# Edge products and sums of a graph layer in rounds of three units

## The chip, the cores and the metric

The kernel runs on one core of a Trainium2 chip. Its time is the device time of one execution in microseconds (us). Five engines work side by side, each through its own list of instructions in order: TensorE (PE: matrix products; its weight loads are shown apart as PEld), VectorE (DVE), ScalarE (ACT), GpSimd (POOL), and SyncE (SP), which issues all the transfers here. They wait for one another on semaphores.

## The reference

One layer of a graph network on 128 graphs of 64 nodes with 128 features. For every ordered pair of nodes (i, j) of a graph an edge network is evaluated, its results are summed over j with the weights of the adjacency (diagonal removed), and a node network adds its result to the node:

```python
edge_feat = concat(ei, ej)                      # (b, 64, 64, 256)
h = edge_feat @ We1 + be1
h = (h - mean(h)) * rsqrt(var(h) + 1e-5) * ge + bge
edge_out = gelu(h) @ We2 + be2                  # exact gelu
messages = einsum('bij,bijd->bid', adjacency * (1 - eye), edge_out)
node_input = concat(slots, messages)            # the same kind of network, with its own weights
return slots + mlp(node_input, Wn1, bn1, gn, bgn, Wn2, bn2)
```

## The kernel before, in words

The 128 graphs are 64 pairs of graphs joined in 32 quads of four graphs (two pairs); a quad is one turn of the loop. In a quad the 4 x 64 x 64 edges are worked through in 16 units of 8 tiles, a tile being 128 edges x 128 features. Because the second product of the edge network is linear, the sum over j is taken ahead of it: what is summed is the gelu.

A unit goes through four engines:

- The edge product (`u_product`, L737) on TensorE: two matmuls build the 8 tiles of the edge network's hidden values, scaled by the standard deviation, out of tables `gmov` and `lsta` that were laid out through memory. They land in one of three PSUM buffers `up` (`U_RING = 3`), so the product of unit u waits until VectorE has read unit u - 3.
- VectorE's scaling (`scale`, L616): `up` times the reciprocal deviation, into `z`.
- ScalarE's gelu (`edge_gelu`, L493): `z` into `g`.
- The weighted sum (`weighted_sum`, L759) on TensorE: eight tiles as 128x32 weights from `wsel`, accumulated in `msg`; in the trace 16 matmul records and 16 weight loads a unit. Units 0 to 7 make up the messages of the first pair, units 8 to 15 those of the second.

Beside that each quad has small work, all of it passing through the single PSUM tile `p`. Three quads are in progress at once. For the quad after the next: feature products (L700, L701), variances (L718) and node products (L705, L707), which lead to the reciprocal deviations. For the next quad: the transpose of r (L724), whose copy `rT` (ScalarE, L467) is stored to memory and loaded back as `rwa`. For the quad before: transposes of the messages (L768), hidden (L775, L776), transposes of n1 (L782), and for the one before that the output products (L788), finished by VectorE's addition `finish` (L606).

Each engine's order is written out by hand. TensorE walks through the 16 units: after every second one (u odd) stands one small product (u = 1: output, 3: features, 5: messages, 7: r, 9: hidden, 11: variances, 13: node products, 15: n1), and then the sums of two units, which were produced two such places earlier (`W_LAG = 4`). ScalarE puts its copies of the small results between the gelus, VectorE its small steps between the scalings, with the output addition behind unit 0. SyncE's queue is in order as well: in each turn the second pair's tables of this quad, the output, the store of the deviations, the store of rT (L264), the load of r (L269), the next quad's tables and deviations (L242, L245, L259), the next input and the next product tables.

Of the kernel before, what the change touches and what calls it, by code (L numbers as in the profile page):

```python
# [14 lines left out]
B, N, D = 128, 64, 128  # L15
# [8 lines left out]
GS = 132  # L24
W_LAG = 4
U_RING = 3
# [22 lines left out]
class Quad:  # L49
# [32 lines left out]

    def batch_count(self, b):

        return self.c * (UNITS // 2) + b + 1

# [7 lines left out]
def build(nc, xw, w1_in, w2_in, const_in, select_in, out):  # L94
    ctx = ExitStack()
    with ctx:
# [217 lines left out]
        def _(pool):  # L314
# [55 lines left out]
            def select_weights(k):  # L370

                pool.wait_ge(x_in[k.ring(X_RING)], k.slot_count(X_RING))
                if (k - 2).exists():
                    pool.wait_ge(sum_done, (k - 2).batch_count(7))
# [72 lines left out]
        def _(act):  # L447
# [14 lines left out]
            def copy_rT(k):  # L462
                act.wait_ge(rT_full, k.count())
                if (k - 1).exists():
                    act.wait_ge(r_stored, (k - 1).count(16))
                src = (p[:, 0:128] if k.c else first_r).rearrange("q (pt tq p) -> q p tq pt", pt=8, tq=4)
                nc.scalar.copy(rT[:].rearrange("q p (tq pt) -> q p tq pt", tq=4), src).then_inc(rT_done, 1)  # L467

            def copy_messages(k, pair):
                act.wait_ge(sum_done, k.batch_count(4 * pair + 3))  # L470
# [17 lines left out]

            def edge_gelu(k, b):

                for u in (2 * b, 2 * b + 1):
                    act.wait_ge(z_done, k.unit_count(u))
                    last = nc.scalar.activation(g[:, u % Z_RING, :, 0:D], z[:, u % Z_RING], ACT.Gelu)  # L493
                last.then_inc(g_done, 1)

# [23 lines left out]
            def iteration(k):  # L519
                for b in range(UNITS // 2):  # L520
                    if k.exists():
                        if b == 0 and k.c == 0:
                            act.wait_ge(ones_done, 1)
                        edge_gelu(k, b)
# [12 lines left out]
                    if b == 6 and (k - 1).exists():  # L537
                        node_gelu(k - 1)
# [4 lines left out]
        def _(dve):  # L543
# [8 lines left out]
            def variance(k):  # L552

                dve.wait_ge(v_full, k.count())
                if (k - 1).exists():
                    dve.wait_ge(s_done, (k - 1).count())
                nc.vector.tensor_scalar(ve[:].rearrange("q a j -> q (a j)"), p[:, 0:2 * N] if k.c else first_v, 0.0, EPS,
                                        ALU.max, ALU.add).then_inc(ve_done, 1)
# [111 lines left out]
            def iteration(k):  # L670
                for u in range(UNITS):
                    if u == 10 and (k - 1).exists():
                        dve.wait_ge(stats_done, (k - 1).count())
# [12 lines left out]
                    if u == 10 and (k - 1).exists():  # L686
# [9 lines left out]
        def _(pe):  # L696
# [44 lines left out]

            def weighted_sum(k, b):

                pe.wait_ge(g_done, k.batch_count(b))
                if b == 0:
                    pe.wait_ge(wsel_done, k.count())
                pair = b // 4
                if b == 4:
                    pe.wait_ge(ms_done[0], k.count())
                elif b == 0 and (k - 1).exists():  # L750
                    pe.wait_ge(ms_done[1], (k - 1).count())
                ws = wsel[k.ring(2)][:].rearrange("q t s -> q (t s)")
                for u in (2 * b, 2 * b + 1):
                    tq = u % 4
# [46 lines left out]
            pe.wait_ge(abT_done, 2)  # L801
            variances(Quad(1), p)
            pe.wait_ge(gmov_const, 2)

            def iteration(k):

                nxt, two, prev, old = (k + 1).exists(), (k + 2).exists(), k - 1, k - 2
                for u in range(UNITS):
                    if k.exists():
                        if k.unit(u) == 1:  # L810
                            pe.wait_ge(ab_done, 2)
                        if k.unit(u) == 2:
                            pe.wait_ge(rT_done, 1)
                        u_product(k, u)
                    if u == 1 and k.c == 0:
                        pe.wait_ge(w2_loaded, 16)
# [4 lines left out]
                                         stop=True).then_inc(fold_full, 1)  # L821
                    if u == 1 and old.exists():
                        node_output(old)
                    if u == 3 and two:
                        if old.exists():
# [5 lines left out]
                        feature_products(k + 2)  # L831
                    if u == 5 and prev.exists():
                        if two:
                            pe.wait_ge(abT_done, (k + 2).count())
                        elif old.exists():
                            pe.wait_ge(out_done, old.count())
                        transpose_messages(prev)
                    if u == 7 and nxt:
                        if prev.exists():
                            pe.wait_ge(mT_done, prev.count())  # L840
                        else:
                            pe.wait_ge(abT_done, (k + 2).count())
                        transpose_r(k + 1, p[:, 0:128])
                    if u == 9 and prev.exists():
                        pe.wait_ge(mT_done, prev.count())
                        if nxt:
                            pe.wait_ge(rT_done, (k + 1).count())
                        node_hidden(prev)
                    if u == 11 and two:
                        if prev.exists():  # L850
                            pe.wait_ge(h_read, prev.count())
                        else:
                            pe.wait_ge(rT_done, (k + 1).count())
                        variances(k + 2, p)
                    if u == 13 and two:
                        pe.wait_ge(ve_done, (k + 2).count())
                        node_products(k + 2, p)
                    if u == 15 and prev.exists():
# [77 lines left out]
```

## Time and profile before

| | |
|---|---|
| median of 3 runs | 747.69 us (745.43 to 749.47) |
| the profiled execution | 744.66 us, span 742.4 us |
| busy: PE / PEld | 704.9 us (95%) / 551.2 us (74%) |
| busy: DVE / ACT / POOL | 674.7 us (91%) / 602.2 us (81%) / 471.9 us (64%) |
| granted TensorE clock | 0.985 of full on average, full from about 40 us on |
| transfers | 114.39 MB, mean 154 GB/s |

The span is the time from the first to the last instruction of the profiled execution; the execution's own time has a little around it. A busy share is an average over the span. What one stage costs is read from the timeline: start of one group of instructions to the start of the next on the same engine. The columns of a timeline row are start and duration in us, the engine, the line, the operation with output and inputs, and the count of instructions merged in the row; in brackets stands idle time ahead of it and what ended it. The duration of a merged row reaches to the end of its last instruction, and neighbours overlap, so starts are what is compared.

### The profile page before, as it was taken

How to read it: one execution, taken by the hardware profiler on the slowest of the kernel's cores; microseconds unless marked ns; L12 is line 12 of the kernel's file. 1: busy time of each engine (PE TensorE's matmuls, PEld its weight loads, DVE VectorE, ACT ScalarE, POOL GpSimd, SP SyncE). 2: the span in 40 equal slices, each digit the busy share in tenths (PEclk: the TensorE clock that was granted, in tenths of full speed). 3: DMA queues.
4: the chain of work that ended last, by engine and by line, in shares of the span. 5: the costliest groups of instructions: out<-in, count | busy, mean ns of one | idle time of the engine just before them, and what ended most of it. 6: DMA issues, size and time to landing. Idle time of an engine off the chain costs nothing.

```text
span 742.4 us, 25734 instructions
## 1 busy us (share of the span) xinstructions
PE 704.9 (95%) x10916; PEld 551.2 (74%) x10916; DVE 674.7 (91%) x811; ACT 602.2 (81%) x774; POOL 471.9 (64%) x832
## 2 busy tenths in 40 slices
PE   4599999999999999999999999999899999999995
PEld 3477777777777777777777777777777777877773
DVE  6789999989998999899989999899899999999993
ACT  4488879878888888878978888888788988888893
POOL 5846667765667766657765666776657775666712
PEclk9599999999999999999999999999999999999998
DMA  5876766876666777676686676787666687766630
GB/s 183 182 169 152 143 162 150 179 171 151 146 152 153 175 173 164 147 156 152 160 186 159 150 157 141 161 182 173 153 135 152 150 186 170 159 147 143 153 72 15
DMA packets 176306, 114.39 MB, mean 154 GB/s; under 512 B 54848, under 2 KB 165440, under 8 KB 176192
## 3 DMA queue, kind: packets, MB, share of 16 engines
q1 hardware_dynamic: 176192, 112.75, 67.2%
q8 instruction: 86, 1.41, 0.9%
q14 instruction: 28, 0.23, 0.1%
HBM read 81.27 MB, written 31.46 MB: 152 GB/s over the span
## 4 chain that ended last, share of the span: by engine, by line
PE 88%; DVE 4%; DMA 3%; issue 2%; ACT 1%; SPq 0%; POOL 0%; POOLq 0%
PE up L737 37%; PE msg L759 33%; PE p L718 3%; DVE z L616 3%; PE p L700 2%; PE p L788 2%; PE p L775 2%; PE p L776 2%; PE p L701 2%; PE p L707 2%; PE p L705 2%; DMA gmov<-store_ab 1%; DMA xin<-in_xw 1%; PE p L768 1%; PE p L782 1%
## 5 line engine op out<-in xcount | busy, mean ns | idle before, releaser
L616 DVE TENSOR_TENSOR z<-up,rwa 128x1024 f32<-128x1024 f32 x512 | 604.0, 1218 | 43.1 <-PE up L737 40.7
L493 ACT ACTIVATE g<-z 128x1024 f32<-128x1024 f32 x512 | 527.7, 1060 | 61.2 <-DVE z L616 56.2
L737 PE MATMUL up<-gmov,lsta 114*128 114x512 f32 x1024 | 310.1, 424 | 17.7 <-issue 9.9
L759 PE MATMUL msg<-g,wsel 128*32 128x129 f32 x8192 | 279.0, 276 | 0.2 <-ACT g L493 0.2
L737 PEld LDWEIGHTS up<-gmov,lsta 114*128 114x128 f32 x1024 | 180.4, 196 | 89.2 <-issue 68.1
L759 PEld LDWEIGHTS msg<-g,wsel 128*32 128x32 f32 x8192 | 209.7, 109 | 46.6 <-issue 23.8
L400 POOL TENSOR_TENSOR vpe<-mv,eps 128x2 f32<-128x2 f32 x32 | 6.3, 198 | 138.9 <-DVE mv L599 138.9
L474 ACT COPY ms<-msg 128x129 f32<-128x129 f32 x64 | 17.1, 267 | 53.2 <-PE msg L759 53.0
L326 POOL CAST ab_hl<-ab 128x512 fp32r<-128x512 f32 x32 | 19.5, 611 | 58.4 <-ACT ab L460 58.4
L344 POOL TENSOR_TENSOR nt<-nt,ve 128x128 f32<-128x128 f32 x93 | 42.8, 460 | 7.3
L328 POOL TENSOR_TENSOR ab_hl<-ab,ab_hl 128x512 fp32r<-128x512 f32 x32 | 41.4, 1294 | 2.6
L345 POOL TENSOR_TENSOR nt<-newton_c,nt 128x128 f32<-128x128 f32 x93 | 37.2, 400 | 7.3
L343 POOL TENSOR_TENSOR nt<-y 128x128 f32<-128x128 f32 x93 | 37.1, 399 | 4.9
L319 POOL TENSOR_TENSOR sq<-abT 128x512 f32<-128x512 f32 x32 | 33.3, 1042 | 6.0 <-ACT abT L454 5.9
L376 POOL TENSOR_TENSOR wsel<-xin,const 128x512 f32<-128x512 f32 x32 | 35.7, 1114 | 0.4 <-PE msg L759 0.4
L348 POOL TENSOR_TENSOR y<-y,nt 128x128 f32<-128x128 f32 x62 | 28.6, 461 | 4.9
L385 POOL TENSOR_TENSOR vb<-v_r,ms 128x256 f32<-128x256 f32 x32 | 19.7, 616 | 14.4 <-ACT ms L474 14.4
L363 POOL TENSOR_TENSOR s_hl<-ve,r 128x128 fp32r<-128x128 f32 x64 | 28.5, 466 | 0.0
L700 PE MATMUL p<-xin,w1c 128*128 128x256 f32 x64 | 20.4, 401 | 6.8 <-DVE w_ab L629 5.9
L367 POOL TENSOR_TENSOR s_hl<-std,s_hl 128x256 fp32r<-128x256 f32 x32 | 23.7, 742 | 4.6
L775 PE MATMUL p<-wc,mT 128*128 128x128 f32 x128 | 24.8, 274 | 0.6 <-ACT mT L480 0.6
L388 POOL TENSOR_TENSOR vb<-vb,w 128x256 f32<-128x256 f32 x32 | 23.7, 740 | 2.5
(107 smaller groups left out, 693.4 us busy)
## 6 DMA issues: line engine op xcount, KB each, us to landing
gmov<-store_ab SPq DMA_DIRECT2D x64, 512.0 KB, 5.4
xin<-in_xw SPq DMA_DIRECT2D x32, 576.0 KB, 7.0
store_ab<-ab_hl SPq DMA_DIRECT2D x32, 512.0 KB, 4.0
gmov<-store_ab SPq DMA_DIRECT2D x64, 256.0 KB, 6.0
store_s<-s_hl SPq DMA_DIRECT2D x32, 256.0 KB, 2.7
lsta<-store_s SPq DMA_DIRECT2D x128, 64.0 KB
out_x<-outs SPq DMA_DIRECT2D x32, 128.0 KB, 5.1
store_r<-rT SPq DMA_DIRECT2D x32, 64.0 KB, 1.8
```

Source lines behind the costliest of these rows:

```text
L319: nc.gpsimd.tensor_tensor(sq[:], abT[:], abT[:], ALU.mult).then_inc(sq_done, 1)
L328: nc.gpsimd.tensor_tensor(ab_hl[:, :, :, 1], ab[:], ab_hl[:, :, :, 0].bitcast(F32), ALU.subtract).then_inc(lo_done, 1)
L343: step(nc.gpsimd.tensor_tensor(nt[:, 0], y[:], y[:], ALU.mult))
L344: step(nc.gpsimd.tensor_tensor(nt[:, 1], nt[:, 0], ve[:], ALU.mult))
L345: step(nc.gpsimd.tensor_tensor(nt[:, 0], newton_c[:, n:n + 1].unsqueeze(2).to_broadcast([128, 2, N]), nt[:, 1], ALU.subtract))
L376: nc.gpsimd.tensor_tensor(wsel[k.ring(2)][:, :, 0:4].rearrange("q (a t) p -> q a t p", a=2), w.unsqueeze(3).to_broadcast([128, 2, 64, 4]), ...
L493: last = nc.scalar.activation(g[:, u % Z_RING, :, 0:D], z[:, u % Z_RING], ACT.Gelu)
L616: nc.vector.tensor_tensor(z[:, u % Z_RING], up[k.unit(u) % U_RING][:], rv.unsqueeze(2).to_broadcast([128, TILES, D]), ALU.mult).then_inc(z ...
L700: nc.tensor.matmul(p[:, 0:256], w1c[:, 0], xT, start=True, stop=True)
L737: last = nc.tensor.matmul(up[n % U_RING][:, 4 * par:4 * par + 4, :].rearrange("q t f -> q (t f)"), selector[:, h], gmov[pair][0:K_ROWS, 2 ...
L759: last = nc.tensor.matmul(msg[32 * c:32 * c + 32, 0:D + 1], ws[:, at0:at0 + 32], g[:, u % Z_RING, tile, 0:D + 1], start=(u % 8 == 0 and tl ...
L775: nc.tensor.matmul(o, mT[:, a], wc[:], start=True, stop=False)
```

## The change

The units of a quad are put into six runs of 3, 3, 2, 3, 3 and 2 units. TensorE makes all edge products of a run, then the small products of that place, then the sums of the run before. The eight places of small products become six: the transpose of r joins the message transposes, and the variances join the hidden products; for that r and the variances use columns 256 to 383 of `p`. The gelu signals after each unit instead of every second one, and the sums wait for each unit. ScalarE's and VectorE's small steps move to other places between the units. The number of PSUM buffers for edge products stays three.

```diff
-W_LAG = 4
+RUNS = ((0, 3), (3, 6), (6, 8), (8, 11), (11, 14), (14, 16))
+RUN_LAG = 1
...
-            def weighted_sum(k, b):
-
-                pe.wait_ge(g_done, k.batch_count(b))
-                if b == 0:
+            def weighted_sum(k, run):
+                if run == 0:
                     pe.wait_ge(wsel_done, k.count())
...
-                for u in (2 * b, 2 * b + 1):
+                for u in range(*RUNS[run]):
+                    pe.wait_ge(g_done, k.unit_count(u))
...
-                for u in range(UNITS):
-                    if k.exists():
...
-                        u_product(k, u)
-                    if u == 1 and k.c == 0:
+                for run, (first, end) in enumerate(RUNS):
+                    for u in range(first, end):
+                        if k.exists():
...
+                            u_product(k, u)
...
-                    if u == 1 and old.exists():
+                    if run == 0 and old.exists():
                         node_output(old)
-                    if u == 3 and two:
+                    if run == 1 and two:
...
-                    if u == 5 and prev.exists():
+                    if run == 2:
                         if two:
                             pe.wait_ge(abT_done, (k + 2).count())
...
-                        transpose_messages(prev)
-                    if u == 7 and nxt:
+                        if prev.exists():
+                            transpose_messages(prev)
+                        if nxt:
+                            transpose_r(k + 1, p[:, 256:384])
+                    if run == 3:
...
+                        if prev.exists():
+                            node_hidden(prev)
+                        if two:
+                            variances(k + 2, p[:, 256:384])
+                    if run == 4 and two:
...
-                    w = u - W_LAG
-                    if w % 2:
-                        of, w = (k, w) if w > 0 else (prev, w + UNITS)
-                        if of.exists():
-                            weighted_sum(of, w // 2)
+                    of, run_of = (k, run - RUN_LAG) if run >= RUN_LAG else (prev, run - RUN_LAG + len(RUNS))
+                    if of.exists():
+                        weighted_sum(of, run_of)
```

ScalarE (the gelu of unit u comes first in each turn, then):

```diff
-                    if b == 0 and (k + 2).exists():
+                        edge_gelu(k, u)
+                    if u == 1 and (k - 1).exists():
+                        copy_messages(k - 1, 1)
+                    if u == 3 and (k + 2).exists():
                         copy_abT(k + 2)
-                    if b == 0 and (k - 1).exists():
-                        copy_messages(k - 1, 1)
-                    if b == 1 and (k - 1).exists():
-                        copy_mT(k - 1)
-                    if b == 2 and (k + 1).exists():
-                        copy_rT(k + 1)
-                    if b == 4 and k.exists():
+                    if u == 5:
+                        if (k + 1).exists():
+                            act.wait_ge(rT_full, (k + 1).count())
+                        if (k - 1).exists():
+                            copy_mT(k - 1)
+                        if (k + 1).exists():
+                            copy_rT(k + 1)
+                    if u == 10 and k.exists():
                         copy_messages(k, 0)
-                    if b == 5 and (k + 2).exists():
+                    if u == 11 and (k + 2).exists():
                         copy_ab(k + 2, p[:])
-                    if b == 6 and (k - 1).exists():
+                    if u == 13 and (k - 1).exists():
                         node_gelu(k - 1)
```

VectorE (the scaling of unit u comes first in each turn, then):

```diff
-                    if u == 0 and (k - 2).exists():
+                    if u == 1 and (k - 2).exists():
                         finish(k - 2)
-                    if u == 8 and (k - 1).exists():
-                        node_sum(k - 1)
-                    if u == 9 and (k - 1).exists():
-                        node_stats(k - 1)
-                    if u == 10 and (k - 1).exists():
-                        node_mean(k - 1)
-                    if u == 10 and (k + 2).exists():
-                        variance(k + 2)
-                    if u == 11 and (k + 2).exists():
-                        first_guess(k + 2)
+                    if u == 10:
+                        if (k + 2).exists():
+                            dve.wait_ge(v_full, (k + 2).count())
+                        if (k - 1).exists():
+                            node_sum(k - 1)
+                        if (k + 2).exists():
+                            variance(k + 2)
+                        if (k - 1).exists():
+                            node_stats(k - 1)
+                    if u == 11:
+                        if (k - 1).exists():
+                            dve.wait_ge(stats_done, (k - 1).count())
+                            node_mean(k - 1)
+                        if (k + 2).exists():
+                            first_guess(k + 2)
```

## Rows read from the trace of the kernel before

**Rows 1.** Busy time of PE, PEld, DVE, ACT, POOL; clock, DMA; one quad.
```profile
358.30:380.00 21.70, 21.70 (x345) 17.07 (x341) 20.55 (x25) 18.48 (x25) 14.63 (x27) 1.00 0.68 154
```

**Rows 2.** Waits of PE: us in total, times, longest.
```profile
PE up L737 <- issue: 9.9, 11, 2.1
```

**Rows 3.** Timeline of PE, one quad and the start of the next.
```profile
361.91 0.60 PE L700 MATMUL p<-xin,w1c 128*128 128x256 f32 x2
...
362.87 1.09 PE L759 MATMUL msg<-g,wsel 128*32 128x129 f32 x32
...
364.93 0.38 PE L768 MATMUL p<-const,ms 128*128 128x128 f32 x2
365.24 1.09 PE L759 MATMUL msg<-g,wsel 128*32 128x129 f32 x32
366.26 1.21 PE L737 MATMUL up<-gmov,lsta 114*128 114x512 f32 x4
367.30 0.27 PE L724 MATMUL p<-const,r 128*128 128x128 f32 x1
367.51 1.09 PE L759 MATMUL msg<-g,wsel 128*32 128x129 f32 x32
...
369.56 0.39 PE L775 MATMUL p<-wc,mT 128*128 128x128 f32 x2
...
370.55 1.09 PE L759 MATMUL msg<-g,wsel 128*32 128x129 f32 x32
371.57 1.21 PE L737 MATMUL up<-gmov,lsta 114*128 114x512 f32 x4
372.70 0.34 PE L718 MATMUL p<-abT 128*64 128x64 f32 x4
...
373.55 1.09 PE L759 MATMUL msg<-g,wsel 128*32 128x129 f32 x32
...
381.06 1.18 PE L737 MATMUL up<-gmov,lsta 114*128 114x512 f32 x4 [0.99 <-issue]
382.08 0.61 PE L788 MATMUL p<-w,g2T 128*128 128x128 f32 x4
382.62 1.09 PE L759 MATMUL msg<-g,wsel 128*32 128x129 f32 x32
```

**Rows 4.** Timeline of PE in narrow windows inside two of these blocks.
```profile
366.61 0.62 PE L737 MATMUL up<-gmov,lsta 114*128 114x512 f32 x2
...
366.04 0.30 PE L759 MATMUL msg<-g,wsel 128*32 128x129 f32 x4
```

**Rows 5.** Timeline of DVE: a quad's start, and its small steps.
```profile
370.66 0.42 DVE L589 TENSOR_TENSOR hpre<-p,vb 128x256 f32<-128x256 f32 x1
...
375.77 2.34 DVE L616 TENSOR_TENSOR z<-up,rwa 128x1024 f32<-128x1024 f32 x2
...
381.81 1.23 DVE L616 TENSOR_TENSOR z<-up,rwa 128x1024 f32<-128x1024 f32 x1 [1.04 <-PE up L737]
382.95 0.41 DVE L606 TENSOR_TENSOR outs<-p,xb 128x256 f32<-128x256 f32 x1
383.28 1.22 DVE L616 TENSOR_TENSOR z<-up,rwa 128x1024 f32<-128x1024 f32 x1
```

**Rows 6.** Timeline of ACT: one gelu.
```profile
372.25 1.06 ACT L493 ACTIVATE g<-z 128x1024 f32<-128x1024 f32 x1 [0.63 <-DVE z L616]
```

**Rows 7.** SP's issues, DMA queue in that window and in all, landing time.
```profile
368.55 0.36 SPq L264 DMA_DIRECT2D store_r<-rT  x1
372.12 0.33 SPq L269 DMA_DIRECT2D rwa<-store_r  x1
...
q8 instruction: 1, 0.02, 2.2%
...
q8 instruction: 86, 1.41, 0.9%
...
store_r<-rT SPq DMA_DIRECT2D x32, 64.0 KB, 1.8
```

More of the change, by code:

```diff
@@ L81, in unit_count, with run_count @@
         return self.unit(u) + 1
-    def batch_count(self, b):
-        return self.c * (UNITS // 2) + b + 1
+    def run_count(self, r):
+        return self.c * len(RUNS) + r + 1
 def schedule(iteration):
@@ L373, in select_weights @@
                 if (k - 2).exists():
-                    pool.wait_ge(sum_done, (k - 2).batch_count(7))
+                    pool.wait_ge(sum_done, (k - 2).run_count(5))
                 w = xin[:, k.ring(X_RING), :, XW:XW + 64]
@@ L465, in copy_rT @@
                     act.wait_ge(r_stored, (k - 1).count(16))
-                src = (p[:, 0:128] if k.c else first_r).rearrange("q (pt tq p) -> q p tq pt", pt=8, tq=4)
+                src = (p[:, 256:384] if k.c else first_r).rearrange("q (pt tq p) -> q p tq pt", pt=8, tq=4)
                 nc.scalar.copy(rT[:].rearrange("q p (tq pt) -> q p tq pt", tq=4), src).then_inc(rT_done, 1)
             def copy_messages(k, pair):
-                act.wait_ge(sum_done, k.batch_count(4 * pair + 3))
+                act.wait_ge(sum_done, k.run_count(3 * pair + 2))
                 if (k - 1).exists():
@@ L487, in node_gelu, with edge_gelu @@
                                      bias=w2[:, BGN_C:BGN_C + 1], scale=w2[:, GN_C:GN_C + 1]).then_inc(g2_done, 1)
-            def edge_gelu(k, b):
-                for u in (2 * b, 2 * b + 1):
-                    act.wait_ge(z_done, k.unit_count(u))
-                    last = nc.scalar.activation(g[:, u % Z_RING, :, 0:D], z[:, u % Z_RING], ACT.Gelu)
-                last.then_inc(g_done, 1)
+            def edge_gelu(k, u):
+                act.wait_ge(z_done, k.unit_count(u))
+                slot = u % Z_RING
+                nc.scalar.activation(g[:, slot, :, 0:D], z[:, slot], ACT.Gelu).then_inc(g_done, 1)
             def lsta_constants(n):
@@ L519, in iteration @@
             def iteration(k):
-                for b in range(UNITS // 2):
+                for u in range(UNITS):
                     if k.exists():
-                        if b == 0 and k.c == 0:
+                        if u == 0 and k.c == 0:
                             act.wait_ge(ones_done, 1)
-                        edge_gelu(k, b)
-                    if b == 0 and (k + 2).exists():
+                        edge_gelu(k, u)
+                    if u == 1 and (k - 1).exists():
+                        copy_messages(k - 1, 1)
+                    if u == 3 and (k + 2).exists():
                         copy_abT(k + 2)
-                    if b == 0 and (k - 1).exists():
-                        copy_messages(k - 1, 1)
-                    if b == 1 and (k - 1).exists():
-                        copy_mT(k - 1)
-                    if b == 2 and (k + 1).exists():
-                        copy_rT(k + 1)
-                    if b == 4 and k.exists():
+                    if u == 5:
[6 more added lines that the diff above has]
+                    if u == 10 and k.exists():
                         copy_messages(k, 0)
-                    if b == 5 and (k + 2).exists():
+                    if u == 11 and (k + 2).exists():
                         copy_ab(k + 2, p[:])
-                    if b == 6 and (k - 1).exists():
+                    if u == 13 and (k - 1).exists():
                         node_gelu(k - 1)
@@ L556, in variance @@
                     dve.wait_ge(s_done, (k - 1).count())
-                nc.vector.tensor_scalar(ve[:].rearrange("q a j -> q (a j)"), p[:, 0:2 * N] if k.c else first_v, 0.0, EPS,
+                nc.vector.tensor_scalar(ve[:].rearrange("q a j -> q (a j)"), p[:, 256:256 + 2 * N] if k.c else first_v, 0.0, EPS,
                                         ALU.max, ALU.add).then_inc(ve_done, 1)
@@ L671, in iteration @@
                 for u in range(UNITS):
-                    if u == 10 and (k - 1).exists():
-                        dve.wait_ge(stats_done, (k - 1).count())
                     if k.exists():
@@ L679, in iteration @@
                         nc.vector.tensor_copy(v_r[:], p[:, D:2 * D]).then_inc(fold_done, 1)
-                    if u == 0 and (k - 2).exists():
+                    if u == 1 and (k - 2).exists():
                         finish(k - 2)
-                    if u == 8 and (k - 1).exists():
-                        node_sum(k - 1)
-                    if u == 9 and (k - 1).exists():
-                        node_stats(k - 1)
-                    if u == 10 and (k - 1).exists():
-                        node_mean(k - 1)
-                    if u == 10 and (k + 2).exists():
-                        variance(k + 2)
-                    if u == 11 and (k + 2).exists():
-                        first_guess(k + 2)
+                    if u == 10:
[13 more added lines that the diff above has]
+                            first_guess(k + 2)
             schedule(iteration)
@@ L740, in u_product @@
                 last.then_inc(u_full, 1)
-            def weighted_sum(k, b):
-                pe.wait_ge(g_done, k.batch_count(b))
-                if b == 0:
+            def weighted_sum(k, run):
+                if run == 0:
                     pe.wait_ge(wsel_done, k.count())
-                pair = b // 4
-                if b == 4:
+                if run == 3:
                     pe.wait_ge(ms_done[0], k.count())
-                elif b == 0 and (k - 1).exists():
+                elif run == 0 and (k - 1).exists():
                     pe.wait_ge(ms_done[1], (k - 1).count())
                 ws = wsel[k.ring(2)][:].rearrange("q t s -> q (t s)")
-                for u in (2 * b, 2 * b + 1):
+                for u in range(*RUNS[run]):
+                    pe.wait_ge(g_done, k.unit_count(u))
                     tq = u % 4
@@ L801, in _ @@
             pe.wait_ge(abT_done, 2)
-            variances(Quad(1), p)
+            variances(Quad(1), p[:, 256:384])
             pe.wait_ge(gmov_const, 2)
@@ L807, in iteration @@
                 nxt, two, prev, old = (k + 1).exists(), (k + 2).exists(), k - 1, k - 2
-                for u in range(UNITS):
-                    if k.exists():
[L810 to L813, printed above, removed]
-                        u_product(k, u)
-                    if u == 1 and k.c == 0:
+                for run, (first, end) in enumerate(RUNS):
+                    for u in range(first, end):
+                        if k.exists():
+                            if k.unit(u) == 1:
+                                pe.wait_ge(ab_done, 2)
+                            if k.unit(u) == 2:
+                                pe.wait_ge(rT_done, 1)
+                            u_product(k, u)
+                    if run == 0 and k.c == 0:
                         pe.wait_ge(w2_loaded, 16)
@@ L836, in iteration @@
                             pe.wait_ge(out_done, old.count())
-                        transpose_messages(prev)
-                    if u == 7 and nxt:
+                        if prev.exists():
+                            transpose_messages(prev)
+                        if nxt:
+                            transpose_r(k + 1, p[:, 256:384])
+                    if run == 3:
                         if prev.exists():
                             pe.wait_ge(mT_done, prev.count())
[L841 to L845, printed above, removed]
                         if nxt:
                             pe.wait_ge(rT_done, (k + 1).count())
-                        node_hidden(prev)
-                    if u == 11 and two:
+                        if prev.exists():
[3 more added lines that the diff above has]
+                    if run == 4 and two:
                         if prev.exists():
                             pe.wait_ge(h_read, prev.count())
[L852 to L855, printed above, removed]
                         pe.wait_ge(ve_done, (k + 2).count())
                         node_products(k + 2, p)
-                    if u == 15 and prev.exists():
+                    if run == 5 and prev.exists():
                         if two:
```

## The prediction

> **What bounds the kernel now.** Read the busy shares of one quad first [rows 1]: in 21.70 us TensorE is busy for all of it, VectorE for 20.55, ScalarE for 18.48. TensorE is the bound, VectorE has barely one microsecond left, and whatever shortens TensorE's quad runs into VectorE soon. Then the waits [rows 2]: TensorE's only repeated wait lies ahead of an edge product, 9.9 us in 11 places, which is not work but a late transfer (last part). Then the timeline of TensorE [rows 3]: each of the eight places of a quad is an edge block (two units, 1.04 us: 366.26 to 367.30), a small product, and a sum block (two units, 1.02 us: 365.24 to 366.26). From start to start the small ones take: features 0.96, message transposes 0.31, the transpose of r 0.21, hidden 0.99, variances 0.85, output 0.54; the four node products are of hidden's shape (0.99), the transposes of n1 of the messages' (0.31); the block ahead of the variances is 0.09 longer (371.57 to 372.70). So 8 x 2.06 + 5.16 + 0.09 = 21.73 us a quad.
>
> Inside the blocks [rows 3, 4]: the second edge matmul starts 0.35 after the first (366.26, 366.61), the other three steps up to 367.30 average 0.23. A unit more costs 0.46, and 0.12 is paid once a block. A sum block is eight sets of four matmuls; the eighth starts 0.80 after the first, 0.114 a set, so a unit more costs 0.46 and about 0.10 is paid once a block.
>
> **The change part by part.**
>
> *Rounds of three.* An edge block of three units takes 1.04 + 0.46 = 1.50, a sum block of three 1.02 + 0.46 = 1.48. A round is edge block, small products, and the sums of the round before:
> run 0: 1.50 + 0.54 + 1.02 (units 14, 15) = 3.06;
> run 1: 1.50 + 0.96 + 1.48 = 3.94;
> run 2: 1.04 + 0.42 + 1.48 = 2.94;
> run 3: 1.50 + 1.84 + 1.02 = 4.36;
> run 4: 1.50 + 0.99 + 1.48 = 3.97;
> run 5: 1.04 + 0.31 + 1.48 = 2.83.
> For run 2 I add one transpose to the 0.31 of two at 0.11, the difference of 0.31 and 0.21 (between 0 and 0.21). For run 3 I add hidden and variances, 0.99 + 0.85; at best 0.09 less, at worst 0.09 more. TensorE alone: 21.10, that is 0.63 less than now.
>
> *The ring of three edge buffers.* It stays at three, so unit 5's product needs unit 2's scaling finished. I walk VectorE through run 0, with the quad's first product at 0. A scaling starts 0.75 after its block starts (381.06 to 381.81), the next thing follows 1.14 later, the output addition holds the next scaling for another 0.33, and a scaling ends 1.22 after it started [rows 3, 5]. Unit 0 is scaled from 0.75, unit 1 from 1.89; the addition, now behind unit 1, starts at 3.03, unit 2's scaling at 3.36, and it ends at 4.58. TensorE is there much sooner: run 0 is the shortest round with three units in it, run 1 starts at 3.06, and unit 5's turn comes at 3.06 + 1.04 = 4.10. It waits 0.48, and as its weights were not loaded ahead it pays the block's first step again, 0.12: 0.60 lost. Bounds: none if VectorE is released 0.6 sooner than I read; 0.7 with a tenth for the signal. I take 0.60, since all its terms have a row. Elsewhere the ring doesn't bind: unit 8 (run 3, at 10.5) needs unit 5, scaled from 6.78 to 8.00; the closest other, unit 2 of the next quad, has its turn at 22.74 and needs unit 15, whose scaling ends at 22.2.
>
> So a quad takes 21.10 + 0.60 = 21.70 against 21.73. What the six places save, the ring gives back, and the period is now that of a chain over VectorE.
>
> *Sums one round behind, a wait for each unit.* The scaled and activated units come closer to their sums. The tightest is unit 13 (run 5). Run 3 starts at 3.06 + 4.54 + 2.94 = 10.54, unit 8's scaling at 11.29; five more spacings of 1.14, plus what VectorE has between units 10 and 13 (370.66 to 375.77 less three spacings, 1.69), put unit 13's scaling at 18.68 and its end at 19.90. Its gelu takes 1.06 [rows 6] and ends near 20.99. Its sum starts at 18.87 + 1.04 + 0.31 + 0.92 = 21.14. It fits by 0.15: taken at nothing, and the first thing to go wrong. What queues behind that wait is all of TensorE.
>
> *Moved copies and waits.* ScalarE now waits ahead of unit 6 for the transpose of r, due at 7.60 + 1.46 = 9.06; unit 5's gelu cannot end before 8.00 + 1.06 = 9.06, so nothing to 0.1, and behind it stand the two copies and the gelu of unit 6, whose sum is 3 us off. VectorE's wait for the variances behind unit 10 is met at 10.54 + 1.50 + 1.84 = 13.9, before that scaling ends at 14.8; behind it stand the hidden sum, the statistics and unit 11. The other PSUM columns for r and variances free them of the message copy, at no cost. These edits: 0, at most 0.1 a quad.
>
> *SyncE's queue.* The store of r starts at 368.55; the next quad's product, without its 0.99 of waiting, would start at 380.07, 21.73 after its own quad's start: so the store goes out 10.2 into the quad. In the new one the copy of r follows 9.06 and two copies: about 9.8. Behind it on the queue stand the load of r, the edge tables and the deviations of the next quad; they gain about 0.4 us of room.
>
> *The 9.9 us of late transfers.* In this quad the load of r is issued 3.57 us after the store [rows 7], against a median of 1.8 to land; 1.75 us late becomes 0.99 of waiting, so 0.7 of room is there. An instruction packet moved in that window [rows 7]; read the same way for each of the 31 quads, all 9 with over 3.1 us have such a packet starting about 1 us behind the store, while most with 1.8 have none near. They come in step with the quads, nearly every third one. Sums two units nearer put TensorE's program 64 instructions (32 a unit: 16 matmuls, 16 weight loads) further on when the store goes out, so this step is broken. By chance, 86 packets in 742 us and a harmful stretch of about 0.8 us would hit 9% of the quads: three, for 2 to 3 us. Bounds 0 and 20; I take 6, between chance and now, 4 us less.
>
> The Trainium skill ("Runtime: NRT & Kernel Launch", Instruction fetch mechanics) says that crossing a 16 KiB block of instructions costs one tail bump, "mostly hidden". By that rule the packets take nothing, the delays have another cause and stay, which is 4 us more than my sum. The trace disagrees, so far as nine coincidences can.
>
> **The sum.** 30 quads x -0.03 = -1; late transfers -4; the prologue is unchanged, and at the end the last sums wait for the gelu alone instead of two blocks, at most -0.5, taken at 0. That is -5 on the profiled execution of 744.66 (span 742.4), which lies 3.0 below the median of 747.69. On the median: 743.
>
> **The rivals.**
> *TensorE gets its whole saving.* VectorE reaches unit 2 in time and a quad is 21.10: 30 x -0.63 = -19, with the transfers -23: 725. For it: VectorE's 20.55 fits into 21.10. Against: the walk, whose terms are all read from rows; an average doesn't help a round of 3.06 us.
> *The sums meet the gelus (the other side).* Unit 13's sum waits. Its room is 0.15; each tenth beyond that is 0.1 x 30 = 3 us. If ScalarE or VectorE comes 0.6 later than I walked it, through the copies now between gelus or the signals between engines that I left out, 0.45 x 30 = 14 more: 757. For it: five hand-overs in that chain without a price. Against: the same walk leaves unit 5 and unit 15 some 0.4 and more.
> *The transfers stay or grow.* The instruction packets fall as often, or twice as often: 747 to 757.
> *Joining blocks saves nothing*, because the 0.12 and 0.10 are not per block: 21.73 plus the ring's wait of 0.60, 762. Against: the steps of [rows 3, 4].
>
> **How the numbers follow.** Forecast (ring gives back the saving) 0.5, its own range 738 to 750; whole saving 0.2; sums meet gelus 0.15; transfers 0.1; nothing saved 0.05. Below 743.9 (0.5% of the median; about what can be told from no change) lie the whole saving and nearly half of the forecast: 0.42. Above 751.4: most of the sums' and half of the transfers' case, nothing saved, a tail of the forecast: 0.25. Between: 0.33. Range 726 to 757.
>
> **What would show it.** Edge block of three 1.50, sum block of three 1.48; one wait per quad of TensorE on VectorE's scaling, about 0.5, at the third product of run 1; quads of 21.7; fewer than 11 long waits at a quad's start. Wrong if quads are 21.1 without that wait, or if TensorE waits for gelus.

## The result, and the profile after

| | before | after |
|---|---|---|
| median | 746.56 us (743.32 to 749.47, 4 runs) | 738.29 us (737.03 to 739.37, 4 runs) |
| profiled execution: span | 742.4 us | 736.7 us |
| busy PE / DVE / ACT in the span | 704.9 / 674.7 / 602.2 us | 695.7 / 658.8 / 611.1 us |

The ratio is 0.9886, 95% interval 0.9856 to 0.9916: 8 us faster, 3 more than forecast. The time did not come from where the change works. TensorE's waits by what ended them (line, waited for, us in total, times, longest; L742 is the edge product here; "issue" is a wait for which the profile shows nothing that ended it) changed kind, compared with [rows 2]:

```profile
PE up L742 <- DVE z L618: 13.0, 33, 1.2
...
PE up L742 <- issue: 1.4, 3, 0.9
```

The long waits ahead of a quad's first product went from 9.9 us to 1.4. In their place stands a new wait on VectorE's scaling, 33 times and 0.4 each, once a quad. The timeline of TensorE over one undisturbed quad shows where, and how long the blocks became (L742 edge products, L762 sums, the rest small products):

```profile
356.47 1.67 PE L742 MATMUL up<-gmov,lsta 114*128 114x512 f32 x6
357.98 0.61 PE L791 MATMUL p<-w,g2T 128*128 128x128 f32 x4
358.52 1.09 PE L762 MATMUL msg<-g,wsel 128*32 128x129 f32 x32
359.55 1.21 PE L742 MATMUL up<-gmov,lsta 114*128 114x512 f32 x4
361.12 0.74 PE L742 MATMUL up<-gmov,lsta 114*128 114x512 f32 x2 [0.37 <-DVE z L618]
361.70 0.60 PE L705 MATMUL p<-xin,w1c 128*128 128x256 f32 x2
...
362.66 1.53 PE L762 MATMUL msg<-g,wsel 128*32 128x129 f32 x48
364.12 1.20 PE L742 MATMUL up<-gmov,lsta 114*128 114x512 f32 x4
365.16 0.38 PE L771 MATMUL p<-const,ms 128*128 128x128 f32 x2
365.38 0.27 PE L729 MATMUL p<-const,r 128*128 128x128 f32 x1
365.58 1.53 PE L762 MATMUL msg<-g,wsel 128*32 128x129 f32 x48
367.04 1.67 PE L742 MATMUL up<-gmov,lsta 114*128 114x512 f32 x6
368.55 0.38 PE L778 MATMUL p<-wc,mT 128*128 128x128 f32 x2
...
369.54 0.34 PE L723 MATMUL p<-abT 128*64 128x64 f32 x4
...
370.38 1.09 PE L762 MATMUL msg<-g,wsel 128*32 128x129 f32 x32
371.40 1.68 PE L742 MATMUL up<-gmov,lsta 114*128 114x512 f32 x6
...
378.19 1.44 PE L742 MATMUL up<-gmov,lsta 114*128 114x512 f32 x5
```

An edge block of three takes 1.51 (356.47 to 357.98), a sum block of three 1.46 (362.66 to 364.12): the blocks came out as read from [rows 3, 4]. From 356.47 to 378.19 the quad takes 21.72, against 21.73. The row at 361.12 is unit 5. It starts 4.65 us into the quad, 0.54 after its turn, and the features follow at 361.70 instead of 361.1. VectorE in the same stretch:

```profile
357.25 2.36 DVE L618 TENSOR_TENSOR z<-up,rwa 128x1024 f32<-128x1024 f32 x2 [0.46 <-PE up L742]
359.52 0.41 DVE L608 TENSOR_TENSOR outs<-p,xb 128x256 f32<-128x256 f32 x1
359.85 4.61 DVE L618 TENSOR_TENSOR z<-up,rwa 128x1024 f32<-128x1024 f32 x4
```

Two scalings, the output addition, then unit 2's scaling from 359.85; 1.22 us later, at 361.07, it ends, and 0.05 after that unit 5's product starts. In [rows 5] the addition stood behind unit 0, but there TensorE came back to that buffer later.

By the starts of the quads' first products in the two timelines: up to the first one +0.83 us; quads 0 and 1 +2.05; quads 2 to 29 -8.62 (618.07 to 609.45); quads 30 and 31, up to the last scaling's end, +0.75; what follows -0.69; together -5.7, the two spans' difference. Of the -8.62, 28 times -0.02 is the shorter quad; the other -8 are the late transfers. SyncE's issues in the quad above:

```profile
366.28 0.36 SPq L265 DMA_DIRECT2D store_r<-rT  x1
368.84 0.33 SPq L270 DMA_DIRECT2D rwa<-store_r  x1
...
370.66 1.29 SPq L260 DMA_DIRECT2D lsta<-store_s  x2
```

Here too the load of r is late, 2.56 us behind the store, but no wait follows at 378.19. It is less late, though, than the 3.57 of [rows 7]. The store goes out 9.80 us into the quad; in the kernel before it was 10.28.

### The profile page after: what moved, and what is told of

Read it like the earlier page. It is cut to its first block, busy times and chain, and to the rows that moved or that the text cites. A ratio compares the mean times of both kernels' runs of the same rounds, so it can differ in the third digit from the quotient of the medians.

```text
span 736.7 us, 25703 instructions
## 1 busy us (share of the span) xinstructions
PE 695.7 (94%) x10916; PEld 558.5 (76%) x10916; DVE 658.8 (89%) x811; ACT 611.1 (83%) x774; POOL 471.3 (64%) x832
## 4 chain that ended last, share of the span: by engine, by line
PE 76%; DVE 17%; issue 4%; DMA 2%; ACT 1%; POOL 0%; SPq 0%; POOLq 0%
PE up L742 29%; PE msg L762 29%; DVE z L618 14%; PE p L723 3%; PE p L705 2%; PE p L706 2%; PE p L778 2%; PE p L779 2%; PE p L712 2%; PE p L710 2%; DVE outs L608 1%; PE p L771 1%; PE p L785 1%; DMA select<-in_pattern 1%; DMA lsta<-store_s 0%
## 5 line engine op out<-in xcount | busy, mean ns | idle before, releaser
L493 ACT ACTIVATE g<-z 128x1024 f32<-128x1024 f32 x512 | 539.9, 1062 | 101.9 <-DVE z L618 87.5
L742 PE MATMUL up<-gmov,lsta 114*128 114x512 f32 x1024 | 302.1, 421 | 21.6 <-DVE z L618 13.0
L762 PE MATMUL msg<-g,wsel 128*32 128x129 f32 x8192 | 267.1, 276 | 1.4 <-ACT ms L475 0.7
L742 PEld LDWEIGHTS up<-gmov,lsta 114*128 114x128 f32 x1024 | 182.7, 196 | 96.7 <-issue 41.2
L762 PEld LDWEIGHTS msg<-g,wsel 128*32 128x32 f32 x8192 | 214.0, 110 | 35.6 <-issue 22.2
L779 PE MATMUL p<-w_h,xin 128*128 128x128 f32 x128 | 24.7, 275 | 0.0
```

What stands on the lines that cost most here:

```text
L493: nc.scalar.activation(g[:, slot, :, 0:D], z[:, slot], ACT.Gelu).then_inc(g_done, 1)
L742: last = nc.tensor.matmul(up[n % U_RING][:, 4 * par:4 * par + 4, :].rearrange("q t f -> q (t f)"), selector[:, h], gmov[pair][0:K_ROWS, 2 ...
L762: last = nc.tensor.matmul(msg[32 * c:32 * c + 32, 0:D + 1], ws[:, at0:at0 + 32], g[:, u % Z_RING, tile, 0:D + 1], start=(u % 8 == 0 and tl ...
L779: last = nc.tensor.matmul(o, xin[:, k.ring(X_RING), a, XT:XT + 128], w_h[:], start=False, stop=True)
```

## The experiments

Each was timed beside runs of the kernel before on the same chip (medians of before 744.83 in the first four, 745.74 in the others), and ratios are to those.

**1. The output addition back behind unit 0.** To see whether the period runs over VectorE.

```diff
-                    if u == 1 and (k - 2).exists():
+                    if u == 0 and (k - 2).exists():
                         finish(k - 2)
```

> The changed kernel with the output addition put back behind unit 0's scaling, where it was before. Theory (a quad's period runs over VectorE in run 0: scaling of units 0, 1, 2 and the addition, then unit 5's product): the output products end 2.04 us into the quad, so the addition behind unit 0 waits until about 2.3, unit 1 is scaled from 2.6, unit 2 from 3.75 and ends at 5.0 instead of 4.59; unit 5's product starts at 5.05 instead of 4.65, the quad takes 22.1 instead of 21.71, and the kernel 30 x 0.4 = 12 us more, 750 us. Rival (VectorE has over a microsecond of room in a quad, so the place of a step of 0.33 us does not matter): quad 21.7, 738 us.

Measured: 746.29 us, ratio 1.0007 (0.9984 to 1.0031): 8 us more than the changed kernel, as much as it had gained. The quad is 21.96, and 30 times 0.25 is 7.5. VectorE and TensorE in one quad, which starts at 360.94:

```profile
361.71 1.23 DVE L618 TENSOR_TENSOR z<-up,rwa 128x1024 f32<-128x1024 f32 x1 [0.46 <-PE up L742]
363.10 0.43 DVE L608 TENSOR_TENSOR outs<-p,xb 128x256 f32<-128x256 f32 x1 [0.16 <-PE p L791]
363.44 4.61 DVE L618 TENSOR_TENSOR z<-up,rwa 128x1024 f32<-128x1024 f32 x4
...
365.84 0.74 PE L742 MATMUL up<-gmov,lsta 114*128 114x512 f32 x2 [0.39 <-DVE z L618]
```

The addition waits for the output products (0.16), and unit 5 starts 4.90 into the quad instead of 4.65. The quad follows by the same 0.25. I had expected 0.4, and 750 us, with the products reaching VectorE 0.14 later than they do. A delay of 0.25 us on an engine with over a microsecond idle per quad costs the full 0.25 each time: the place decides, not the share.

**2. The addition behind unit 2.**

```diff
-                    if u == 1 and (k - 2).exists():
+                    if u == 2 and (k - 2).exists():
                         finish(k - 2)
```

> The changed kernel with the output addition moved behind unit 2's scaling. Theory (the chain over VectorE in run 0 sets the period): unit 2's scaling starts at 3.05 instead of 3.38, unit 5's product at 4.32 instead of 4.65 (its turn comes at 4.11), the quad takes 21.38, and the kernel 30 x 0.33 = 10 us less, 728 us. Rival (TensorE's own work sets the period, and the wait seen at unit 5 would only move to another place, or VectorE is full): quad 21.7, 738 us.

Measured: 728.89 us, ratio 0.9772 (0.9741 to 0.9803), the quad 21.36. The theory's 728 and 21.38 stand, the rival falls. VectorE and TensorE, quad start 353.78:

```profile
354.56 3.49 DVE L618 TENSOR_TENSOR z<-up,rwa 128x1024 f32<-128x1024 f32 x3 [0.47 <-PE up L742]
357.97 0.41 DVE L608 TENSOR_TENSOR outs<-p,xb 128x256 f32<-128x256 f32 x1
...
356.85 1.99 PE L742 MATMUL up<-gmov,lsta 114*128 114x512 f32 x6
358.68 0.60 PE L705 MATMUL p<-xin,w1c 128*128 128x256 f32 x2
```

The block of run 1 still takes 1.83 instead of 1.51: unit 5 waits 0.2, and 0.1 is the weight load it then pays.

This trace also bears on the late transfers. Its long waits, and the store and load of r in the same quad with the next quad's first product:

```profile
PE up L742 <- issue: 0.2, 1, 0.2
...
363.59 0.36 SPq L265 DMA_DIRECT2D store_r<-rT  x1
365.85 0.33 SPq L270 DMA_DIRECT2D rwa<-store_r  x1
...
375.16 1.20 PE L742 MATMUL up<-gmov,lsta 114*128 114x512 f32 x4
```

From the store to that product are 11.57 us, hardly more than the 11.46 of an undisturbed quad of the kernel before, since the quad became shorter. The long waits are gone all the same, because the load is less late: at most 2.44 us behind the store in quads 2 to 28, against 3.18 to 3.70 in the eight quads there that end in a long wait behind a late load. Where it is more than 0.4 us late, an instruction packet starts between 0.3 us ahead of the store and 0.3 behind it, instead of about 1 behind.

**3. The kernel before with 64 more instructions of TensorE ahead of the first quad.** To test the forecast's reason for the late transfers.

```diff
             variances(Quad(1), p)
+            for _ in range(16):
+                nc.tensor.matmul(msg[0:32, 0:32], ident[:, 0:32], ident[:, 0:32], start=True, stop=True)
             pe.wait_ge(gmov_const, 2)
```

> The kernel before with 16 tiny extra products (64 instructions of TensorE) into an unused place ahead of the first quad, where TensorE waits for transfers anyway; nothing else is changed. Theory (instruction packets of TensorE delay the store of r in every third quad, because of where they fall in its program): the packets fall 64 instructions earlier in the quad, out of the store's window; of the 10 long waits ahead of a quad's first product at most 3 stay, and 745 to 747 become 737 to 740 us, the quad staying at 21.73. Rival (the store is late for another reason, such as the load of the transfers, and the packets only happen to be there): the long waits stay, 747 us.

Measured: 750.19 us, ratio 1.0058 (1.0033 to 1.0082). 1.8 us of it are the extra products themselves, ahead of the first quad; the rest I can't place (the profiled execution, 746.83, is the fastest of the ten). TensorE's long waits:

```profile
PE up L737 <- issue: 8.4, 10, 1.6
```

They stayed. In the trace the instruction packets still start about 1.1 us (once 1.7) behind the store in nearly every third quad, only mostly in other quads (3, 6, 9, 13, 16, 19, 23, 26 instead of 2, 5, 8, 12, 15, 19, 22, 25). My step "64 instructions further on breaks the step" was wrong.

**4. The changed kernel with 192 more**, the same edit with 48 products.

> The changed kernel with 48 tiny extra products (192 instructions of TensorE) ahead of the first quad, so that with the 64 by which the sums were drawn nearer the packets of 256 instructions fall as they did in the kernel before. Theory (instruction packets): a packet starts about 1 us behind the store of r in every third quad again, the load of r comes 1.4 to 1.9 us late in some 10 quads, and as there is 1.06 us of room here instead of 0.7, each costs 0.4 to 0.9: 4 to 8 us more, 742 to 746. Rival (the long waits went because the copy of r comes 0.4 us earlier, whatever the packets do): no change, 738 us.

Measured: 740.46 us, ratio 0.9929 (0.9904 to 0.9954); the first product starts 2.2 us later than without them, which is the difference to 738.29. The long waits:

```profile
PE up L742 <- issue: 1.6, 3, 1.1
```

As many as without the extra products, and no packet came back to about 1 us behind the store: the rival holds, and not the 742 to 746 of my theory. The count of instructions ahead is not what matters; that left the other difference, the time of the store.

**5. The kernel before with r copied one gelu earlier.** Nothing else is changed.

```diff
                 for u in (2 * b, 2 * b + 1):
+                    if u == 5 and (k + 1).exists():
+                        copy_rT(k + 1)
                     act.wait_ge(z_done, k.unit_count(u))
...
-                    if b == 2 and (k + 1).exists():
-                        copy_rT(k + 1)
```

> The kernel before with one step moved: ScalarE copies the transpose of r ahead of unit 5's gelu instead of behind it and the copy of the messages' neighbour, so the store of r goes out about 9.65 us into the quad instead of 10.28. Theory (room: the loads for the next quad need 10.8 us from the store to the next quad's first product, so the kernel before has 0.7 us to spare and the changed one, with its store at 9.80, 1.06): 1.3 us to spare cover most of the delays of 1.4 to 1.9; the long waits ahead of a quad's first product fall from 9.9 us to 3 or less, the quad stays 21.73, and 745 becomes 738 to 740. Rival (the long waits went because TensorE's new order lets the instruction packets fall elsewhere, and room is not what counts): 745, long waits of 8 us and more.

Measured: 735.01 us, ratio 0.9859 (0.982 to 0.9898). One copy moved by 0.6 us gives as much as the whole change. No long wait is left at all; these are the first and the only other rows of the edge product among TensorE's waits (the first is the kernel's start):

```profile
PE up L737 <- DMA lsta<-store_s: 7.0, 1, 7.0
...
PE up L737 <- DVE z L616: 0.3, 1, 0.3
```

And the latest of these transfers, SyncE's issues and TensorE's next quad:

```profile
361.97 0.36 SPq L264 DMA_DIRECT2D store_r<-rT  x1
365.05 0.33 SPq L269 DMA_DIRECT2D rwa<-store_r  x1
...
366.87 1.29 SPq L259 DMA_DIRECT2D lsta<-store_s  x2
...
374.06 1.21 PE L737 MATMUL up<-gmov,lsta 114*128 114x512 f32 x4
```

The load is 3.08 us behind the store, against 3.57 in [rows 7], and the quad still starts on time, 21.73 after the one ahead. But the move did more than add room. Of the nine quads with a late load in the kernel before, seven now have it 1.82 behind the store, which is the undisturbed time, and no other load is later than 2.77. Theory and result agree in the time, and yet the delays of 1.4 to 1.9 that the room was to cover did not come. An estimate from the two traces, by the 10.8 us from store to product that the expectation works with: these smaller delays with the old room would leave some 1.5 us of waits, the old delays with the new room some 2. This run does not tell the two apart.

**6. The changed kernel with r copied behind unit 6's gelu.**

```diff
                         if (k - 1).exists():
                             copy_mT(k - 1)
-                        if (k + 1).exists():
-                            copy_rT(k + 1)
+                    if u == 6 and (k + 1).exists():
+                        copy_rT(k + 1)
```

> The changed kernel with the copy of r moved behind unit 6's gelu, so the store of r goes out at about 10.9 us instead of 9.80. Theory (room): nothing to spare is left, every late store or load of r is a wait ahead of the next quad; a third of the quads lose 0.5 to 1.2 us and some others a few tenths, 8 to 12 us in all: 746 to 750 instead of 738. Rival (the packets' new places): 738 to 740.

Measured: 761.27 us, ratio 1.0192 (1.0145 to 1.0238), 23 more than the changed kernel, twice what I expected.

```profile
PE up L742 <- issue: 20.0, 16, 3.6
```

The direction is the theory's; the size is not. With the store at 10.9 the packets again start about 1.1 behind it, as in the kernel before (six quads of 23.5 and more), while at 9.80 they started 0.3 to 0.5 behind it, once 1.1, and the delays were 0.6 to 1.4. So where the store falls relative to the packets has a share as well, which I had dropped too soon after experiment 4. The first two quads alone lost 5 us more: TensorE waits 3.6 us ahead of quad 1, the granted clock falls to its lower level (1.2 GHz) there, and over the two quads it is 0.84 of full against 0.92 in the changed kernel. Behind a wait of 2.4 us it falls again at the start of quad 27, 0.93 of full over that quad. So part of the 23 is the clock, which the theory left out. Like experiment 5 this run changes room and place together.

**7. VectorE's scaling cut to half** (four of eight tiles, the other half of `z` set to zero once ahead of the loop): TensorE's own work. This kernel leaves out half of the layer's scaling, so its output is not the layer's.

```diff
...
-                nc.vector.tensor_tensor(z[:, u % Z_RING], up[k.unit(u) % U_RING][:],
-                                        rv.unsqueeze(2).to_broadcast([128, TILES, D]), ALU.mult).then_inc(z_done, 1)
+                nc.vector.tensor_tensor(z[:, u % Z_RING, 0:4], up[k.unit(u) % U_RING][:, 0:4],
+                                        rv[:, 0:4].unsqueeze(2).to_broadcast([128, 4, D]), ALU.mult).then_inc(z_done, 1)
```

> The changed kernel with VectorE scaling only the first four of a unit's eight tiles (the other half is left at zero), so VectorE has time to spare and TensorE's own work is what is left. Theory (rounds of three save TensorE 0.63 us a quad, and the ring of three edge buffers takes 0.6 back through VectorE): the wait at unit 5 goes and a quad takes 21.10. Rival (the rounds save TensorE less than read from the blocks): quads of 21.4 to 21.7 without any wait.

Measured: 717.02 us, one run. The busy times of one quad (length, PE, PEld, DVE, ACT, POOL; clock, DMA):

```profile
348.86:369.93 21.07, 21.07 (x345) 17.35 (x341) 11.83 (x24) 18.46 (x25) 14.60 (x27) 1.00 0.75 162
```

21.07 without a gap, against 21.10 worked out. The rounds of three do save TensorE 0.66 us a quad (21.73 less 21.07).

**8. Runs in the order 2, 3, 3, 2, 3, 3.** The same work, but the short round with the output products is one of two units, so its buffers are free early.

```diff
-RUNS = ((0, 3), (3, 6), (6, 8), (8, 11), (11, 14), (14, 16))
+RUNS = ((0, 2), (2, 5), (5, 8), (8, 10), (10, 13), (13, 16))
...
-                    if u == 3 and (k + 2).exists():
+                    if u == 2 and (k + 2).exists():
                         copy_abT(k + 2)
-                    if u == 5:
+                    if u == 4:
                         if (k + 1).exists():
                             act.wait_ge(rT_full, (k + 1).count())
...
-                    if u == 10 and k.exists():
+                    if u == 9 and k.exists():
                         copy_messages(k, 0)
-                    if u == 11 and (k + 2).exists():
+                    if u == 10 and (k + 2).exists():
                         copy_ab(k + 2, p[:])
...
-                    if u == 10:
+                    if u == 9:
                         if (k + 2).exists():
                             dve.wait_ge(v_full, (k + 2).count())
...
-                    if u == 11:
+                    if u == 9:
                         if (k - 1).exists():
                             dve.wait_ge(stats_done, (k - 1).count())
```

> The changed kernel with the runs in the order 2, 3, 3, 2, 3, 3, so that no round of three is followed within 3.1 us by one whose third product needs its last scaling; ScalarE's and VectorE's small steps stand at the places where their inputs are then ready (copies of the feature products behind unit 2, of messages and r behind unit 4, first pair behind unit 9, node products behind unit 10; VectorE's block behind unit 9). Theory (the ring binds only behind the short run 0): no wait for a scaling, a quad of 21.10 to 21.2, 738 less 30 x 0.6: 720 to 723. Rival (VectorE is full; 20.2 us of work in 21.1 cannot be packed): waits come back at another unit, 21.4 and more, 729 and more.

Measured: 717.47 us, ratio 0.961 (0.9584 to 0.9635): 21 us below the changed kernel with full work, and as fast as experiment 7. One quad's busy times, and TensorE's waits:

```profile
324.21:345.25 21.04, 21.04 (x345) 17.33 (x341) 20.06 (x25) 18.36 (x25) 14.66 (x27) 1.00 0.76 167
```

```profile
PE up L742 <- issue: 3.4, 6, 1.1
...
PE up L742 <- DVE z L618: 1.6, 4, 0.4
```

VectorE works 20.06 of 21.04 us and TensorE never waits for it in the quad; the four waits for a scaling lie in the last two quads. What is left of waits in the loop are six late transfers.

## Why the prediction was right, point by point

- *What bounds the kernel, and the blocks.* Right: 1.51 and 1.46 for blocks of three; TensorE alone 21.07 (experiment 7) for 21.10.
- *The ring gives the saving back.* Right, and the core of the case: unit 2's scaling ends 4.60 us into the quad (4.58 forecast), unit 5 starts at 4.65, the quad takes 21.71 (21.70). Experiments 1 and 2 move the one addition in that chain by a place and the quad moves with it; experiment 8 takes the chain away by the order of the runs. The Trainium skill ("Perfetto Trace Analysis", Optimization Strategy) says that a gap that repeats on the engine that should be saturated can mean too little buffer space for the next tile. The trace agrees, 0.54 us late at the same unit in every quad; but experiment 8 took it away with the same three buffers.
- *Sums one round behind.* No cost, as taken. Unit 13's gelu ends 0.6 ahead of its sum, where I had 0.15: VectorE's small steps between units 10 and 13 took 1.2 us (unit 10's scaling starts 13.62 into the quad, unit 13's 18.24; less three spacings) instead of 1.69, for the most part because one of them became three times shorter (below).
- *Late transfers.* The term that was mis-sized: -4 forecast, -8 measured, more than the whole difference of the spans. That its sign was right is in part luck, for the reason that it was priced by was wrong. The step that failed is "64 instructions further on when the store goes out, so this step is broken": experiments 3 and 4 moved the program by 64 and 192 and the number of long waits stayed. What the runs show in its place is the time of the store, which acts in two ways. One is room: I had the 0.4 one paragraph higher and did not price it, and 0.7 became about 1.1. The other is that the load is less late: 0.6 to 1.4 us in six quads, where it was 1.4 to 1.9 in nine, with the packets mostly 0.3 to 0.5 behind the store in place of 1. An estimate from the two traces: the old delays with the new room would leave some 4 us of waits, the new delays with the old room some 2. Experiment 2 has the smaller delays with nearly the old room, and 0.2 us of long waits; no run has the old delays with more room, so whether room alone would do is not shown.
- *Unchanged start and end.* Wrong by 3 us in the other sense: the first product comes 0.83 later, quads 0 and 1 take 2.05 more, with three waits for a scaling of 1.9 in all, and quads 30 and 31, which have no products for later quads, 0.75 more; beside the wait at unit 5 TensorE's sums wait there once a quad, 0.37, for ScalarE's copy of the messages. This I saw in the timeline and did not test further.
- *The total.* On the profiled executions -5.7 against -5 is closer than the terms deserve: the transfers gave 4 more than forecast and the start and end took 3 of it back. The medians differ by 8 because the profiled execution of before lies 1.9 below its median and that of the changed kernel 0.7 above.

What stays open: why the late stores and instruction packets coincide. In both kernels and all the variants every store from quad 1 on that took over 3 us has such a packet starting 0.4 to 1.7 us behind it (a late one in quad 0 of experiment 8 has none), but packets 1.5 behind also stand beside stores that took 1.8 in experiment 5, and no run moved the packets by themselves. The Trainium skill ("Runtime: NRT & Kernel Launch", Instruction fetch mechanics) has the cost of crossing a block of instructions "mostly hidden". If the packets are what makes the stores late, experiments 2 and 5 agree with that, with 0.2 us of long waits and none, and experiment 6 does not, with 20.0.

## What to carry to other kernels

Before counting what fewer, longer blocks save on the busiest engine, walk the round that is shortest together with the buffers it hands over: here one addition of 0.33 us in that round was worth 9 us on an engine with a microsecond to spare. Order the rounds so that the short one holds the fewest buffers. And look at when each transfer chain that crosses the loop is issued, at its room and at how late it lands: a copy moved ahead of one gelu gave as much as the whole rewrite, and most of the delays went with it.

## What the runs showed of the hardware that was not expected

The same small step of VectorE, the first guess of the reciprocal root, took 0.58 us on the mean in the kernel before and 0.20 in the changed one. In the kernel before it ran beside a product on GpSimd and ended 0.09 after it; in the changed one GpSimd was idle until its last 0.02 us. VectorE and GpSimd of before, then the step after:

```profile
375.24 0.61 DVE L563 TENSOR_SCALAR y<-ve 128x128 int32<-128x128 int32 x1
...
375.15 0.61 POOL L406 TENSOR_TENSOR n<-hpre,rstd 128x256 f32<-128x256 f32 x1
```

```profile
373.47 0.19 DVE L565 TENSOR_SCALAR y<-ve 128x128 int32<-128x128 int32 x1
...
373.64 0.20 POOL L401 TENSOR_TENSOR vpe<-mv,eps 128x2 f32<-128x2 f32 x1 [5.66 <-DVE mv L601]
```

The Trainium skill ("SBUF — State Buffer", SBUF: two separate sides) has the two engines share a port pair that one of them holds for a whole instruction, if VectorE's instruction runs in a performance mode with two ports, or reads two SBUF tensors while GpSimd's reads SBUF. The rows agree in that the step ends behind the product; they do not show its mode, and 0.09 us behind the product is less than the 0.19 that the step takes alone. No run took it apart.
